# Root and reciprocal on compact rows, spread by selecting matmuls, in a four-layer attention kernel

**Profiler page.** One profiled execution on the slowest core, in us unless ns is written; L12 is line 12 of the kernel. 1 busy time (PEld: TensorE's weight loads), 2 busy tenths in 40 slices (PEclk: granted clock), 3 DMA queues, 4 the chain that ended last, 5 costly groups with the idle time before them and its releaser, 6 DMA issues. The chain is left out here.

```text
span 6395.0 us, 151199 instructions
## 1 busy us (share of the span) xinstructions
PE 5146.5 (80%) x63886; PEld 3314.4 (52%) x63886; DVE 4097.1 (64%) x7828; ACT 2978.6 (47%) x4342; POOL 1581.0 (25%) x869
## 2 busy tenths in 40 slices
PE   3837999999964839999999757779575699999996
PEld 2614555555542615666666435555352366666663
DVE  5546888888855527777777642324455477777784
ACT  1323666666642315666666522212222366666663
POOL 2024444444312032233222110000301322322221
PEclk7657999999986659999999877769765799999998
DMA  3425555555403434555555111110151555555540
GB/s 72 69 45 161 161 162 162 162 162 162 148 7 63 70 106 156 169 163 162 168 170 171 51 27 51 47 38 1 37 83 28 151 178 168 163 163 172 171 130 15
DMA packets 559421, 726.21 MB, mean 114 GB/s; under 512 B 195354, under 2 KB 471994, under 8 KB 546362
## 3 DMA queue, kind: packets, MB, share of 16 engines
q1 hardware_dynamic: 547226, 701.17, 37.8%
q10 hardware_dynamic: 11520, 15.37, 1.0%
HBM read 450.42 MB, written 264.09 MB: 112 GB/s over the span
## 5 line engine op out<-in xcount | busy, mean ns | idle before, releaser
L1227 DVE TENSOR_REDUCE maxima<-ps 100x1 f32<-100x482 f32 (+1 forms) x4608 | 2719.1, 649 | 889.9 <-PE ps L1072 880.3
L1182 ACT ACTIVATE probs<-ps 128x800 f32<-128x800 f32 (+1 forms) x2304 | 1800.9, 835 | 654.2 <-PE ps L1093 652.5
L1072 PE MATMUL ps<-kst,qst 48*100 48x482 bf16 (+1 forms) x4608 | 1114.3, 410 | 107.9 <-DMA qst<-cross_q_parts 51.5
L1279 POOL TENSOR_TENSOR kparts<-kf,zero 128x1444 bf16<-128x1444 f32 x192 | 498.3, 2595 | 2273.9 <-ACT kf L1154 2243.9
L1110 PE MATMUL ps<-probs,vals 128*9 128x100 f32 x36864 | 1012.5, 250 | 7.9 <-ACT probs L1182 0.8
L1093 PE MATMUL ps<-qst,kst 128*128 128x200 bf16 (+1 forms) x9216 | 999.6, 250 | 10.6 <-DMA qst<-nparts 4.3
L1093 PEld LDWEIGHTS ps<-qst,kst 128*128 128x128 bf16 (+1 forms) x9216 | 759.0, 98 | 250.3 <-issue 124.9
L1110 PEld LDWEIGHTS ps<-probs,vals 128*9 128x9 f32 x36864 | 734.3, 90 | 259.7 <-issue 219.3
L1072 PEld LDWEIGHTS ps<-kst,qst 48*100 48x100 bf16 x4608 | 341.1, 119 | 627.5 <-DVE maxima L1227 328.4
L1160 ACT ACTIVATE vals<-ps 128x512 f32<-128x512 f32 (+1 forms) x288 | 162.1, 563 | 465.8 <-PE ps L1055 465.8
L1044 PE MATMUL ps<-ident,ctok 128*128 128x128 f32 (+1 forms) x1152 | 194.6, 290 | 213.8 <-DMA ctok<-in_ctx_dram 110.1
(11 more groups left out here) (251 smaller groups left out, 5193.9 us busy)
## 6 DMA issues: line engine op xcount, KB each, us to landing
kst<-ctx_k_stack SPq DMA_DIRECT2D x96, 2888.0 KB
ctx_k_stack<-kparts SPq DMA_DIRECT2D x192, 541.5 KB
ctx_k_stack<-kparts SPq DMA_DIRECT2D x192, 361.0 KB
ctok<-in_ctx_dram SPq DMA_DIRECT2D x96, 704.0 KB
ctx_k_stack<-kparts SPq DMA_DIRECT2D x192, 180.5 KB
c<-in_ctx_dram SPq DMA_DIRECT2D x32, 704.0 KB
o_sums<-osb SPq DMA_DIRECT2D x96, 200.0 KB
qst<-cross_q_parts SPq DMA_DIRECT2D x1152, 12.5 KB
```

Of the source, the lines that this page charges most:

```text
L1072: nc.tensor.matmul(ps[0:N, at:at + w], g.qst[s][row0:row0 + CROWS, j, N * e:N * e + N], g.kst[s][row0:row0 + CROWS, j, a:a + w], start=Tru ...
L1182: nc.scalar.activation(probs[kt % 2][hf][0:kts[kt], :].rearrange("p (k n) -> p k n", k=2), src, ACT.Exp).then_inc(exp_done, 1)
L1227: nc.vector.reduce_max(maxima[:, col:col + 1], ps[0:N, at:at + widths[c]], AX.X).then_inc(m_read, 1)
L1279: return nc.gpsimd.tensor_tensor(out, src, g.zero[0:src.shape[0], 0:1].to_broadcast(list(src.shape)), ALU.add)
```

**Starting point.**

| | before |
|---|---|
| median of three runs | 6407.64 us (6407.46 to 6416.72) |
| profiled execution | 6396.8 us, its span 6395.0 us |
| TensorE matmul busy | 5146.5 us (80%) |
| VectorE busy | 4097.1 us (64%) |
| ScalarE busy | 2978.6 us (47%) |
| GpSimd busy | 1581.0 us (25%) |
| granted TensorE clock, mean | 0.866 of full speed |

**Computes.**

```python
def _ln(x):                                   # L0, L3; L1 and L2 have gamma, beta too
    mu = jnp.mean(x, axis=-1, keepdims=True)
    var = jnp.var(x, axis=-1, keepdims=True)
    return (x - mu) * jax.lax.rsqrt(var + LN_EPS)

x_norm = modulate(_ln(x), shift_a, scale_a)   # t * (1 + scale) + shift, per batch
attn_w = jax.nn.softmax(jnp.einsum('bhqd,bhkd->bhqk', q, k) * scale, axis=-1)
attn_out = jnp.einsum('bhqk,bhkd->bhqd', attn_w, v)      # self-attention, 100 keys
x = x + gate_a[:, None] * (attn_out @ W_proj + b_proj)   # no gate in L1
q_c = _ln(x) @ W_qc + b_qc                               # L1: x without a norm
x = x + cross_attention(q_c, context) @ W_cproj + b_cproj    # 1444 context tokens
x_norm2 = modulate(_ln(x), shift_m, scale_m)
x = x + gate_m[:, None] * (jax.nn.gelu(x_norm2 @ W_mlp1 + b_mlp1) @ W_mlp2 + b_mlp2)
```

**Patch.** The variance matmul takes eight selecting matrices (column c holds 1/128) and adds all chunks up in one bank, so that row c of an 8x400 tile is the variance of chunk c. The epsilon, the root and the reciprocal are each one instruction on that tile. Eight matmuls with a column of the identity, repeated 128 times, spread row c over the 128 partitions of bank c. VectorE multiplies by scale and by the bank in one instruction for each batch, ScalarE adds the shift; GpSimd has no part in it. The denominators come in 128x400 instead of 128x3200: row 8h+c holds head h of chunk c. One reciprocal inverts them, eight matmuls with a selector spread them to the banks, and VectorE multiplies. The MLP phase gets a tile h1, layer 2 a tile u, in place of den.

```diff
 
-def dve_variance(g, dve, sq, eps, var_full, var_read):
+def pe_variance(g, pe, sq, squared, var_full):
+
+    for c in chunks(pe):
+        pe.wait_ge(squared, c + 1)
+        ins = g.nc.tensor.matmul(g.ps[0:NCH, 0:CH], g.colsel[:, c, :], tok(sq, c), start=(c == 0), stop=(c == NCH - 1))
+    ins.then_inc(var_full, 1)
+
+
+def dve_rstd(g, dve, eps, var_full, var_read, std_ready, rstd_ready):
+    dve.wait_ge(var_full, 1)
+    g.nc.vector.tensor_scalar(g.rows[:, :], g.ps[0:NCH, 0:CH], eps, None, ALU.add).then_inc(var_read, 1)
+    dve.wait_ge(std_ready, 1)
+    g.nc.vector.reciprocal(g.rows[:, :], g.rows[:, :]).then_inc(rstd_ready, 1)
+
+
+def act_std(g, act, var_read, std_ready):
+    act.wait_ge(var_read, 1)
+    g.nc.scalar.activation(g.rows[:, :], g.rows[:, :], ACT.Sqrt).then_inc(std_ready, 1)
+
+
+def pe_spread_rstd(g, pe, rstd_ready, spread):
+
+    pe.wait_ge(rstd_ready, 1)
+    for c in chunks(pe):
+        g.nc.tensor.matmul(bank(g, c), g.ident[0:NCH, c:c + 1].to_broadcast([NCH, P]), g.rows[:, :],
+                           start=True, stop=True).then_inc(spread, 1)
+
+
+def dve_normalize(g, dve, xc, spread, normed):
     for c in chunks(dve):
-        dve.wait_ge(var_full, c + 1)
-        g.nc.vector.tensor_scalar(tok(sq, c), bank(g, c), eps, None, ALU.add).then_inc(var_read, 1)
-
-
-def act_std(g, act, sq, var_read, std_ready):
-    for c in chunks(act):
-        act.wait_ge(var_read, c + 1)
-        g.nc.scalar.activation(tok(sq, c), tok(sq, c), ACT.Sqrt).then_inc(std_ready, 1)
-
-
-def dve_rstd(g, dve, sq, std_ready, rstd_ready):
+        dve.wait_ge(spread, c + 1)
+        g.nc.vector.tensor_tensor(tok(xc, c), tok(xc, c), bank(g, c), ALU.mult).then_inc(normed, 1)
+
+
+def dve_scale(g, dve, xn, mul, spread, scaled):
     for c in chunks(dve):
-        dve.wait_ge(std_ready, c + 1)
-        g.nc.vector.reciprocal(tok(sq, c), tok(sq, c)).then_inc(rstd_ready, 1)
-
-
-def pool_normalize(g, pool, xc, sq, rstd_ready, normed):
-    for c in chunks(pool):
-        pool.wait_ge(rstd_ready, c + 1)
-        g.nc.gpsimd.tensor_tensor(tok(xc, c), tok(xc, c), tok(sq, c), ALU.mult).then_inc(normed, 1)
-
-
-def dve_modulate(g, dve, xn, mul, add, normed, modulated):
-
...
                                         base=0, pattern=[[-1, P]], channel_multiplier=1).then_inc(diag, 1)
                 nc.gpsimd.memset(g.meaner[:, :], 1.0 / P).then_inc(consts, 1)
+                nc.gpsimd.memset(g.colsel[:, :, :], 0.0).then_inc(cleared, 1)
+                pool.wait_ge(cleared, 2)
+                for c in range(NCH):
+                    nc.gpsimd.memset(g.colsel[:, c, c:c + 1], 1.0 / P).then_inc(consts, 1)
                 nc.gpsimd.memset(g.zero[:, :], 0.0).then_inc(consts, 1)
...
+                dve.wait_ge(diag, 1)
+                for c in range(NCH):
+                    nc.vector.tensor_copy(g.densel[:, c, :].rearrange("p (h d) -> p h d", d=HD),
+                                          g.ident[:, :].rearrange("p (h d) -> p h d", d=HD)[:, :, c:c + 1].to_broadcast([P, HEADS, HD])).then_inc(consts, 1)
                 dve.wait_ge(cturned, 1)
                 nc.vector.tensor_copy(g.condT[:, :], g.ps[:, 7 * BANK:7 * BANK + B]).then_inc(ccopied, 1)
...
                 free = A.bank_read if attn else None
                 if norm:
                     pe_linear(g, pe, [g.meaner[:, :]], [src_tok], x_ready, x_per, free, mean_full)
-                    pe_linear(g, pe, [g.meaner[:, :]], [lambda c: tok(sq, c)], squared, 1, centered, var_full)
-                    free = var_read
+                    pe_variance(g, pe, sq, squared, var_full)
+                    pe_spread_rstd(g, pe, rstd_ready, spread)
+                    free = None
                 for i, (w, bias, dram, scale) in enumerate(projections):
                     pe_linear(g, pe, [w], [lambda c: tok(xin, c)], xin_ready, xin_per, free, full[i])
...
             @block.vector
             def _(dve):
                 if attn:
-                    dve_attention_close(g, dve, attn, A)
+                    dve_attention_close(g, dve, attn, A, sq)
                 if norm:
                     dve_center(g, dve, src, xn, mean_full, centered)
-                    dve_variance(g, dve, sq, eps, var_full, var_read)
-                    dve_rstd(g, dve, sq, std_ready, rstd_ready)
+                    dve_rstd(g, dve, eps, var_full, var_read, std_ready, rstd_ready)
                     if mod:
-                        dve_modulate(g, dve, xn, mod[0], mod[1], normed, modulated)
+                        dve_scale(g, dve, xn, mod[0], spread, scaled)
+                    else:
+                        dve_normalize(g, dve, xn, spread, normed)
                 for i, (w, bias, dram, scale) in enumerate(projections):
                     for c in chunks(dve):
...
             def _(act):
                 if attn:
-                    act_attention_close(g, act, attn, A)
+                    act_attention_close(g, act, attn, A, sq)
                 if norm:
                     act_square(g, act, xn, sq, centered, squared)
-                    act_std(g, act, sq, var_read, std_ready)
+                    act_std(g, act, var_read, std_ready)
+                    if mod:
+                        act_shift(g, act, xn, mod[1], scaled, modulated)
                 for i in range(npart):
                     act_split(g, act, sq, parts[i], f_ready[i], high[i], rest[i], middle[i])
 
             @block.gpsimd
             def _(pool):
-                if attn:
-                    pool_attention_close(g, pool, A)
-                if norm:
-                    pool_normalize(g, pool, xn, sq, rstd_ready, normed)
                 for i in range(npart):
                     pool_split(g, pool, sq, parts[i], high[i], rest[i], middle[i], low[i])
...
 
 
 def pe_attention_close(g, pe, attn, A):
+    pe.wait_ge(A.recip, 1)
+    for c in chunks(pe):
+        g.nc.tensor.matmul(bank(g, c), g.densel[:, c, :], g.den[:, :], start=True, stop=True).then_inc(A.den_spread, 1)
     pe_linear(g, pe, [attn["w"]], [lambda c: tok(g.oT, c)], A.o_ready, 1, None, A.full)
 
 
-def dve_attention_close(g, dve, attn, A):
+def dve_attention_close(g, dve, attn, A, moved):
     nc = g.nc
+    nc.vector.reciprocal(g.den[:, :], g.den[:, :]).then_inc(A.recip, 1)
     for c in chunks(dve):
-        nc.vector.reciprocal(tok(g.den, c), tok(g.den, c)).then_inc(A.recip, 1)
+        dve.wait_ge(A.den_spread, c + 1)
+        nc.vector.tensor_tensor(tok(g.oT, c), tok(g.oT, c), bank(g, c), ALU.mult).then_inc(A.divided, 1)
     if attn["gate"] is None:
         for c in chunks(dve):
             dve.wait_ge(A.full, c + 1)
@@ -472,18 +502,12 @@
         for c in chunks(dve):
             dve.wait_ge(A.bank_read, c + 1)
             for b in batches_of(c):
-                nc.vector.scalar_tensor_tensor(out=tok(g.xT, b, N), in0=tok(g.den, b, N),
+                nc.vector.scalar_tensor_tensor(out=tok(g.xT, b, N), in0=tok(moved, b, N),
                                                scalar=attn["gate"][:, bass.ds(b, 1)], in1=tok(g.xT, b, N),
                                                op0=ALU.mult, op1=ALU.add).then_inc(A.gated, 1)
 
 
-def pool_attention_close(g, pool, A):
-    for c in chunks(pool):
-        pool.wait_ge(A.recip, c + 1)
-        g.nc.gpsimd.tensor_tensor(tok(g.oT, c), tok(g.oT, c), tok(g.den, c), ALU.mult).then_inc(A.divided, 1)
-
-
-def act_attention_close(g, act, attn, A):
+def act_attention_close(g, act, attn, A, moved):
     for c in chunks(act):
         act.wait_ge(A.divided, c + 1)
         g.nc.scalar.activation(tok(g.oT, c), tok(g.oT, c), ACT.Identity, bias=attn["vb"]).then_inc(A.o_ready, 1)
@@ -492,7 +516,7 @@
     for c in chunks(act):
         act.wait_ge(A.full, c + 1)
 
-        g.nc.scalar.activation(tok(g.den, c), bank(g, c), ACT.Identity, bias=attn["b"]).then_inc(A.bank_read, 1)
+        g.nc.scalar.activation(tok(moved, c), bank(g, c), ACT.Identity, bias=attn["b"]).then_inc(A.bank_read, 1)
 
 
...
@@ -503,12 +527,13 @@
         sem = Sems(g, st)
         xn = st.enter_context(nc.sbuf_tensor(f"xn{g.serial}", [P, T], F32))
         sq = st.enter_context(nc.sbuf_tensor(f"sq{g.serial}", [P, T], F32))
+        h1 = st.enter_context(nc.sbuf_tensor(f"h1_{g.serial}", [P, T], F32))
         h2 = st.enter_context(nc.sbuf_tensor(f"h2_{g.serial}", [P, T], F32))
-        hidden = [g.oT, g.den, sq, h2]
+        hidden = [g.oT, h1, sq, h2]
         A = attention_close_sems(sem)
         centered, squared, std_ready, rstd_ready = sem("centered"), sem("squared"), sem("std_ready"), sem("rstd_ready")
         mean_full, var_full, var_read = sem("mean_full"), sem("var_full"), sem("var_read")
-        normed, modulated = sem("normed"), sem("modulated")
+        spread, scaled, modulated = sem("spread"), sem("scaled"), sem("modulated")
         h_full = [sem(f"hidden_full{m}") for m in range(4)]
         h_ready = [sem(f"hidden_ready{m}") for m in range(4)]
...
@@ -527,11 +553,10 @@
 
             @block.vector
```

(101 more changed lines are left out.)

**After the run.** The edit saved 2.4% of the run time.

The changed kernel takes 6257.97 us (median of four, 6251.39 to 6263.52) where the kernel before takes 6408.63 us (now the median of four as well): a ratio of 0.9762, with a 95% interval of 0.9745 to 0.9779. That is 150.7 us less. The mean granted clock went from 0.866 to 0.881.

The account below looks back on a forecast made before the run. VectorE's 120 full-width reciprocals in norms and closes were taken to set the end between attention loops. Norms 109, closes 45 and loops 6 make 160 us, less 3 for function tables: 157, so 6250 us, range 6212 to 6295.

Parts of the forecast that it names:

- norms: Nine norms between the attention loops: fewer VectorE reciprocals let scaling start earlier, together 109 us gained.
- closes: Six attention closes: the mean pass starts about 16 us after the start instead of 23.5, 45 us in all.
- loops: Attention loops hardly change; each cross-attention drain issues three fewer queued transfers of 0.64 us, about 6 us in all.
- function tables: Tables that load later behind the shift on ScalarE: about 3 us taken off the summed gain of 160.
- Six modulated norms: Scaling starts 15 us earlier but scaling and shift take longer; about 13 us remain each, 78 for six.
- two plain ones: Two norms without modulation: 8 us each, 16 together, since the spread stands ahead of the projection on TensorE.
- layer 2's: Layer 2's norm: a gain of 15 us.
- The start of scaling: MLP phase of layer 0: after variance, add, root, reciprocal and spreading matmul, scaling starts near 1866.6, 15 us earlier.
- Scaling and shift: Modulated norm: scaling, with the shift behind it now on ScalarE, takes about 10.5 us where modulation took 8.51.
- cold spreading matmul (about 1.4): Norm, between reciprocal and scaling: one spreading matmul at low clock, about 1.4 us, before scaling can start.
- The strongest way to the slower side: Clock 0.5 through spread and projection, doubled scaling and shifting, strided denominator transfers delaying loops: 6430 us; chance of slower 0.02.

**Why the prediction was right, and where it was not.**

The prediction was 6250 us in a range of 6212 to 6295; 6257.97 was measured. The direction and the cause hold. The size is partly luck: norms and closes were put at 154 us and gave 134.5 in the profiled executions.

The predicted gain was 157 us, the profiled one 142. The norms gave 35 us less than their term and the closes 11 more, each measured alone, and 4.5 more came where both were changed. The loops gave 5.6 less than their term, the 3 us taken off for function tables were not lost, and 7 us came from phases that no term speaks of. The last 9 us up to the 150.7 of the medians come from which executions were profiled: the one before lay 11.8 us below its median, the one after 2.5.

**Main cause: the reciprocals on VectorE.** A float32 reciprocal of 128x400 takes 2.6 us, 120 of them stood in eights on the path, and the change leaves 15. When only the reciprocals of the kernel before were replaced by a cheap instruction of the same shape, with everything else at full width, it took 6215.57 us, 188.7 us less than unchanged on the same chip; GpSimd's products, the wide adds and the roots were all still there, so their going is not needed for a gain of the size measured. When 60 reciprocals were put into the changed kernel, it rose to 6410.78 us, the time of the kernel before within 0.2%, and its norm and close phases grew by 153.8 us for 152.7 us of added busy time: nothing hid them. The Trainium skill's page "VectorE: DVE Perf Modes", section "First, the fixed hardware budget", says that the reciprocal is an iterative divide with a repeat count of 8 on the first slices of the pipe. The traces agree that it is a slow operation: 2.60 us, where a product of 128x400 with a bank takes 0.57 us.

**Why not the whole 266 us.** 105 reciprocals fewer, at a pace of 2.53 us (20.23 us for eight), are 266 us; the phases gained 134.5. The test with 60 reciprocals put back measures what is paid back: with 45 of the 120 still missing, 114 us at that pace, the time is that of the kernel before. As far as the timelines of layer 0 show, it is paid in passes that formerly ran under the reciprocals and now stand alone. In a close TensorE's spread (7.4 us) and projection (5.5 us) follow one another, where before the projection ran chunk by chunk behind the reciprocals. In a norm the variance must be complete before the one root; then come a spread of 9.8 to 11.0 us and the scaling. Only the part that the spread's low clock costs was tested by itself (below, about 31 us); the split of the rest is argued from the timelines. The prediction had this form of sum, and it is why it did not promise 266.

**Norms: 109 us predicted, 73.8 measured** (with the closes put back and only the norms changed). Six modulated norms gave 63.7 us (12.1 each in the first projections, 9.1 in the MLP phases) where 78 were predicted, two plain ones 5.6 instead of 16, and layer 2's 4.5 instead of 15. The start of scaling was right: in the MLP phase of layer 0 it came 10.5 us after the last centring, where 10.3 was worked out and 25.4 was the time before. Scaling and shift were right too: 10.9 us, where 10.5 was predicted. The step that failed is the spread, which the prediction priced as one "cold spreading matmul (about 1.4)" and otherwise, for the modulated norms and layer 2's, at nothing. All eight of its matmuls were cold, that is, at a granted clock of 0.50. They keep TensorE busy all that time, and the projection waits behind them. The pass took 11.03 us at a granted clock of 0.50, half speed (1.2 GHz), with TensorE busy for 10.96 of 11.00 us, and the projection behind it began in the cold as well. Three things follow.

- In layer 2 the prediction moved the norm's end with its start, by 15 us; measured were 6.7 with the whole change. The wide kernel scaled eight chunks in 3.89 us after the reciprocals, and the new one is held to 10.63 us by the spread.
- In the MLP phase of layer 0 the first gelu did come about 22 us sooner after the phase's start, as the terms say (20.5 for close and norm). But the phase gained only 17.1 us. Before, TensorE had run the first eight chunks of the projection under the modulation and was ahead; now it is busy with the spread until 1841.4, starts the 32 chunks of the projection cold (a clock of 0.68 over the first 9.6 us), and gelu waits for it. From the first gelu to the first chunk of the output's bias it is 24.5 us instead of 19.8. The lines before, then after:

```profile
1883.55 8.15 PE L101 MATMUL ps<-xn,w_L 128*128 128x400 f32 x16 [22.46 <-DVE xn L146]
1890.35 1.28 ACT L563 ACT_TABLE_LOAD   x1 [28.08 <-DVE xn L146]
1891.64 3.99 ACT L563 ACTIVATE oT<-ps,b_L 128x400 f32<-128x400 f32 x8
...
1911.46 0.59 ACT L569 ACTIVATE xn<-ps,b_L 128x400 f32<-128x400 f32 x1 [2.09 <-PE ps L101]
```

```profile
1830.44 11.03 PE L141 MATMUL ps<-rows,ident 8*128 8x400 f32 x16 [3.89 <-DVE rows L129]
...
1841.40 24.76 PE L101 MATMUL ps<-xn,w_L 128*128 128x400 f32 x64
...
1843.13 1.28 ACT L584 ACT_TABLE_LOAD   x1
1844.42 1.08 ACT L584 ACTIVATE oT<-ps,b_L 128x400 f32<-128x400 f32 x2
...
1868.88 0.59 ACT L590 ACTIVATE xn<-ps,b_L 128x400 f32<-128x400 f32 x1 [2.09 <-PE ps L101]
```

- A plain norm was put at 8 us. In the phase of layer 0 with gate and plain norm, the time from the first centring to the first reading of the projection fell from 27.8 to 23.3 us, 4.6 us, because spread (10.76 us) and projection (7.25 us) now stand in a row.

The test of it: with the same spread taken over 128 rows, 120 of them zero, the pass fell to 7.33 us, the projection behind it ran at 1.00, and the kernel took 6219.77 us; against the changed kernel that is 0.49% of the time of before, about 31 us. The rule in the Trainium skill's "TensorE: Matmul & The Clock Gate", section "What's actually happening", is that a monitor sets the clock by how busy TensorE has been of late. By that rule alone the clock should have come up in the spread over 8 rows. It did not, and over 128 rows it did; the measurement decides.

**Closes: 45 us predicted, 56.2 measured** (with the norms put back and only the closes changed). The term, 7.5 us for each of the six, was too small everywhere: they gave 8.3 to 10.1 us. Its count of what a close must do holds: in the MLP phase of layer 0 the mean pass started 15.3 us after the close, where 16 was predicted and 23.5 was the time before, 8.2 us sooner. What the term left out is the mean pass itself, which was partly cold and is now warm (6.46 us, now 5.54), so that the first centring came 8.9 us sooner (25.1 us after the start before, 16.2 after). The close of self-attention in layer 0, with a gate, shows more of the same: a mean pass of 7.60 us became 5.54, and the first centring came 10.3 us sooner (30.0 and 19.7 us) in the kernel with both changes.

**Attention loops: 6 us predicted, 0.4 measured** in the six loops that the smaller transfers touch, and neither number can be told from nothing. The queue does issue less: in the drain of layer 0's cross-attention one 0.52 us transfer stands where four of 0.6 us stood, and the next phase began 9.0 instead of 10.3 us after the last copy out of PSUM had begun. But the six loops took between 4644 and 4661 us in the seven profiled executions; the kernel with cheap instructions, whose loops are those of the kernel before, was about 11 us longer in them. The same holds for layer 2's attention, 5.9 us shorter after the change, where only a buffer was exchanged. With the closes alone put back it was 2.0 us shorter than before, with the norms alone put back 0.1; with the 60 reciprocals added to the changed kernel, which leave this phase's code alone, it was 2.1 us longer than before. Its cause stays open.

**Function tables: 3 us of loss predicted, none found.** The table for gelu was already loaded behind the last modulation: 0.1 us behind it before and 0.1 us behind the last shift now, 1.28 us both times, in the MLP phase of layer 0.

**The strongest way to the slower side** was a clock at 0.5 through spread and projection, with doubled costs of scaling and held-back loops. Its first part did come true in the norms and cost about 31 us, by the test with 128 rows. Scaling and shift together took 10.9 us, not twice the 10.5; and the loops were not held back beyond their own variation.

**What to carry to other kernels.**

Where one slow instruction repeats over chunks on the path, count what runs under it before counting the gain: 266 us of reciprocals were removed and 134.5 us came back, in the main because passes beneath them then stood alone. Take roots and reciprocals on as few elements per partition as possible, since 8 partitions cost as much as 128. When TensorE is used as a spreader, look at its granted clock over that very pass, and try the same pass with zero rows added. And before a difference of 10 us between two profiles is explained, see how much the untouched phases differ: here the attention loops alone moved by 16.

**What the runs showed of the hardware beyond that.**

- A float32 matmul over 8 rows, 128 columns wide, issued back to back for 11 us, did not bring the granted clock up from 0.50, in any of nine norms; over 128 rows, mostly zeros, the pass in the MLP phase of layer 0 had a mean of 0.76 and 1.00 behind it. It was so in the timeline of layer 2 too (the pass in the changed kernel, then in the kernel with the 128 rows):

```profile
3690.23 10.63 PE L141 MATMUL ps<-rows,ident 8*128 8x400 f32 x16 [3.90 <-DVE rows L129]
```

```profile
3672.25 7.33 PE L141 MATMUL ps<-rows,ident 128*128 128x400 f32 x16 [3.90 <-DVE rows L129]
```

- A variance pass with 8 columns of weights takes the 5.54 us of the one with 128, and keeps a clock that is already up: the window around it stands at 1.00.
- The cheap stand-in for the reciprocal was slower than expected: eight took 7.29 us beside GpSimd's products, where the same kind of instruction took 3.89 us for eight in layer 2 of the kernel before, beside only the last product. One by one, the first two, begun before GpSimd's first product, took 0.36 us each, and the other six, beside the products, 1.19 each; in layer 2 the one that fell beside the last product took 1.20 us and the others 0.39 to 0.48. The first row is the kernel with the stand-ins, the second the kernel before:

```profile
1816.64 7.29 DVE L132 TENSOR_SCALAR sq<-sq 128x400 f32<-128x400 f32 x8
```

```profile
3792.42 3.89 DVE L1513 TENSOR_SCALAR nx_L<-nx_L,gamma_L,beta_L 128x400 f32<-128x400 f32 x8
```

The Trainium skill's page "SBUF — State Buffer", section "Who interferes with whom", says that a VectorE instruction of this kind may take a port pair that it shares with GpSimd, and that the other then waits. The products fit, being slower too: a mean of 1124 to 1171 ns there against 1028 to 1039 beside the reciprocals.
